# Layers of the tower spread between the table picks of two steps, and ids laid in gapped runs from the third block on

**Profile.** How to read it: one execution, slowest core, us unless ns; L and a number is a source line. 1 busy time by engine, 2 the same in 40 slices (tenths; PEclk the granted TensorE clock), 3 DMA queues, 4 the chain that set the end, 5 groups by cost and what they waited for, 6 DMA issues and landing times.

```text
span 387.5 us, 14067 instructions
## 1 busy us (share of the span) xinstructions
PE 339.1 (88%) x6290; PEld 320.3 (83%) x6290; DVE 241.6 (62%) x471; ACT 154.1 (40%) x262; POOL 270.5 (70%) x274
## 2 busy tenths in 40 slices
PE   0687887769999999999999997999999999987876
PEld 0686787659999998999899887899998988976866
DVE  3799469817955794568775684568864685432021
ACT  2451453222453335324453335323552335324334
POOL 6887777777777777777777777777777777770010
PEclk9998998968999999999999999999999999998699
DMA  6995344354423444326332534226432532151310
GB/s 179 247 239 114 101 111 141 96 179 153 112 63 71 158 113 122 70 57 201 98 93 65 190 86 115 71 58 207 105 89 62 197 83 56 53 203 43 147 32 1
DMA packets 33925, 44.39 MB, mean 115 GB/s; under 512 B 19051, under 2 KB 25832, under 8 KB 33866
## 3 DMA queue, kind: packets, MB, share of 16 engines
q1 hardware_dynamic: 24314, 25.95, 23.1%
q0 software_dynamic: 8512, 17.31, 16.2%
q10 hardware_dynamic: 1040, 0.24, 0.3%
HBM read 32.98 MB, written 10.49 MB: 112 GB/s over the span
## 4 chain that ended last, share of the span: by engine, by line
PE 65%; SPq 9%; DMA 8%; DVE 7%; issue 6%; ACT 5%; ACTq 0%
PE p_pick L463 30%; PE p_gram L482 13%; PE p_mlp L488 9%; SPq L260 8%; PE p_mlp L509 6%; PE p_turn L439 4%; DMA work<-in_tbl 4%; DVE onehot L819 3%; DVE parts L825 3%; DMA work<-in_dense_t 2%; DMA gram_dram<-work 2%; PE p_mlp L525 2%; ACT emb_t L641 1%; PE p_turn L509 1%; ACT work L666 1%
## 5 line engine op out<-in xcount | busy, mean ns | idle before, releaser
L396 POOL DMA_INDIRECT emb<-in_tbl,idx x262 | 267.2, 1020 | 80.7 <-issue 76.8
L819 DVE TENSOR_SCALAR onehot<-ids_wide,row_no 125x512 fp32r<-125x512 uint16 (+2 forms) x382 | 200.0, 574 | 62.1 <-PE p_pick L463 57.8
L463 PE MATMUL p_pick<-onehot,parts 125*128 125x256 f32 x1248 | 169.6, 292 | 23.2 <-DVE parts L825 17.8
L463 PEld LDWEIGHTS p_pick<-onehot,parts 125*128 125x128 f32 x1248 | 157.8, 196 | 25.9 <-issue 18.1
L641 ACT ACTIVATE emb_t<-p_pick 128x512 f32<-128x512 f32 (+1 forms) x46 | 39.9, 867 | 80.9 <-PE p_pick L463 80.9
L482 PE MATMUL p_gram<-emb_t 128*27 128x27 f32 x4096 | 60.0, 196 | 11.5 <-issue 4.2
L482 PEld LDWEIGHTS p_gram<-emb_t 128*27 128x27 f32 x4096 | 49.0, 107 | 24.1 <-issue 14.5
L647 ACT ACTIVATE emb_t<-p_turn 128x512 f32<-128x512 f32 x60 | 43.7, 732 | 32.4 <-PE p_turn L439 32.2
L439 PE MATMUL p_turn<-ident,emb 128*128 128x128 f32 x256 | 39.3, 280 | 0.5 <-ACT emb_t L647 0.5
L488 PE MATMUL p_mlp<-z_parts,w_parts 117*128 117x256 f32 (+2 forms) x252 | 35.9, 300 | 3.2 <-DVE z_parts L836 2.7
L488 PEld LDWEIGHTS p_mlp<-z_parts,w_parts 117*128 117x128 f32 (+2 forms) x252 | 33.3, 204 | 4.2 <-DVE z_parts L836 3.3
(11 more groups left out here) (39 smaller groups left out, 97.4 us busy)
## 6 DMA issues: line engine op xcount, KB each, us to landing
gram_dram<-work SPq DMA_DIRECT2D x8, 864.0 KB
work<-in_tbl SPq DMA_DIRECT2D x9, 480.0 KB
emb<-in_tbl,idx POOLq DMA_INDIRECT x262, 2.8
gram_dram<-work SPq DMA_DIRECT2D x8, 416.0 KB, 4.5
ids_wide<-in_ids_p SPq DMA_DIRECT2D x24, 128.2 KB, 3.6
work<-gram_dram SPq DMA_DIRECT2D x84, 29.2 KB
ids_wide<-in_ids_p SPq DMA_DIRECT2D x15, 129.0 KB
emb<-in_tbl SPq DMA_DIRECT2D x2, 480.0 KB
```

What stands on the lines that cost most here:

```text
L396: pool.indirect_dma_start(emb[:, h, slot], None, tables[f], bass.IndirectOffsetOnAxis(idx[:, b, h, at:at + 1], 0),).then_inc(landed, 16)
L463: last = pe.matmul(p_pick[w % 2][:, cols], rows, onehot[:, hot, cols], start=c == 0 and part == 0 and n == tables_of(w)[0], stop=c == CHUN ...
L819: dve.tensor_scalar(onehot[:, made % ONEHOTS, 0:runs * run], ids, row_no[0:ROWS, number:number + 1], None, ALU.is_equal)\
```

**Old kernel.**

| what | value |
|---|---|
| median of 3 runs | 391.7 us (387.4 to 394.48) |
| profiled execution | 389.47 us, its span 387.5 us |
| TensorE busy (granted clock 0.965 on average) | 339.1 us, 88% of the span |
| VectorE busy | 241.6 us, 62% |
| ScalarE busy | 154.1 us, 40% |
| GpSimd busy | 270.5 us, 70% |
| TensorE's share of the chain that ended last | 65% |
| of it, picks (L463) | 30% |
| of it, Gram products (L482) | 13% |
| waits of TensorE between 90 and 343 us, all that are listed | 2.7 us for z, 1.0 us in grams, 0.8 us in layer 2 |

**Task.**

```python
e = jnp.stack([tbl_f[ids[:, f]] for f in range(27)], axis=1)   # 2048 samples x 27 features x 128
x = jnp.einsum('bfd,bgd->bfg', e, e)
z = x[:, tril_i, tril_j].reshape(2048, -1)                     # 351 pairs below the diagonal
h = jnp.concatenate([z, dense_ctx], axis=1)                    # + 16 dense columns = 367
h = jnp.maximum(h @ W_top1 + b_top1, 0.0)                      # 367 x 512
h = jnp.maximum(h @ W_top2 + b_top2, 0.0)                      # 512 x 256
y = h @ W_top3                                                 # 256 x 1
```

**Patch.** On TensorE layer 1 of block b - 1 is cut into its four parts of 128 hidden units, each put between picks late in the step; each of its products with a chunk of z waits for that chunk alone. Layer 2 (in two halves, now with the hidden part as the outer loop) and layer 3 of a block run in the step after, between picks of banks 1 and 2. The Gram products and the turns also stand at other places of the step. ScalarE's and VectorE's orders follow. The ids of the picked features lie in one run for blocks 0 and 1 (before: banks 0 to 2 of every block) and in three runs with a gap of one element from block 2 on (before: banks 3 to 5 of every block).

```diff
--- before.py
+++ after.py
@@ -39,7 +39,8 @@
 ONEHOTS = 5
 
 
-IDS = [(1, 2 * BLOCK, 0)] * 3 + [(3, 171, 1)] * 2 + [(3, 87, 5)]
+PLAIN = [(1, 2 * BLOCK, 0)] * 5 + [(1, BLOCK, 0)]
+RUNS = [(3, 171, 1)] * 5 + [(3, 87, 5)]
 IDS_WIDE = 3 * (171 + 1)
 IDS_LAST = 3 * (87 + 1)
 IDS_ALL = (PBANKS - 1) * IDS_WIDE + IDS_LAST
@@ -85,6 +86,10 @@
                 i, j = max(i, j), min(i, j)
                 rows.append(i * (i - 1) // 2 + j)
     return rows
+
+
+def ids_of(b, w):
+    return PLAIN[w] if b < 2 else RUNS[w]
 
 
 def row_of(place, p):
@@ -264,7 +269,7 @@
         @block.sync
         def _(sp):
             def load_wide(b, w):
-                runs, run, _ = IDS[w]
+                runs, run, _ = ids_of(b, w)
                 n = runs * (run + 1)
                 sp.dma_start(ids_wide[:, w * IDS_WIDE:w * IDS_WIDE + n], ids_p[b:b + 1, w, 0:n].broadcast_to([P, n]))\
                     .then_inc(wide_in[w], 16)
@@ -493,7 +498,6 @@
             def layer1(b, parts_of_h1):
                 if b == 0:
                     pe.wait_ge(weight_split, W_PIECES)
-                pe.wait_ge(z_split, (b + 1) * ZCHUNKS)
                 for n in parts_of_h1:
                     if n == 0:
 
@@ -501,6 +505,8 @@
                     elif n >= 2:
                         pe.wait_ge(hid1_out, b * N1 + (n - 1))
                     for c in range(ZCHUNKS):
+                        if n == 0:
+                            pe.wait_ge(z_split, b * ZCHUNKS + c + 1)
                         last = product1(p_mlp[n % 2], n, c)
                     last.then_inc(sum1_done, 1)
 
@@ -511,12 +517,13 @@
                                      stop=n == N1 - 1 and wp == 1)
                 return last
 
-            def layer2(b):
+            def layer2(b, parts_of_h1):
                 pe.wait_ge(hid1_split, (b + 1) * N1)
-                for m in range(N2):
-                    for n in range(N1):
+                for n in parts_of_h1:
+                    for m in range(N2):
                         last = product2(p_mlp[m], m, n)
-                    last.then_inc(sum2_done, 1)
+                        if n == N1 - 1:
+                            last.then_inc(sum2_done, 1)
 
             def layer3(b):
                 pe.wait_ge(hid2_out, (b + 1) * N2)
@@ -552,40 +559,56 @@
                 grams(0, 3)
 
             def step(b):
+
+
                 turn(b, 0, 0)
                 pick(b + 1, 0, early)
                 if b > 1:
                     grams(b - 1, 3)
+                pick(b + 1, 0, late)
                 turn(b, 0, 1)
-                pick(b + 1, 0, late)
+                if b > 1:
+                    layer2(b - 2, range(0, 2))
+                pick(b + 1, 1, early)
                 turn(b, 0, 2)
-                pick(b + 1, 1, early)
+                if b > 1:
+                    layer2(b - 2, range(2, N1))
+                pick(b + 1, 1, late)
                 turn(b, 0, 3)
-                pick(b + 1, 1, late)
-                pick(b + 1, 2)
+                pick(b + 1, 2, early)
+                if b > 1:
+                    layer3(b - 2)
+                pick(b + 1, 2, late)
+                grams(b, 0)
                 turn(b, 1, 0)
                 pick(b + 1, 3, early)
+                pick(b + 1, 3, late)
+                layer1(b - 1, [0])
                 turn(b, 1, 1)
-                grams(b, 0)
-                pick(b + 1, 3, late)
-                layer1(b - 1, range(0, 2))
+                grams(b, 1)
+                pick(b + 1, 4, range(0, 2))
+                layer1(b - 1, [1])
+                pick(b + 1, 4, range(2, 4))
                 turn(b, 1, 2)
-                layer1(b - 1, range(2, N1))
-                grams(b, 1)
-                pick(b + 1, 4, early)
+                pick(b + 1, 4, range(4, 6))
+                layer1(b - 1, [2])
+                pick(b + 1, 4, range(6, SMALL))
                 turn(b, 1, 3)
-                pick(b + 1, 4, late)
+                pick(b + 1, 5, range(0, 3))
                 grams(b, 2)
-                layer2(b - 1)
+                pick(b + 1, 5, range(3, 6))
+                layer1(b - 1, [3])
+                pick(b + 1, 5, range(6, LARGE))
                 if b == LAST - 1:
                     grams(b, 3)
-                pick(b + 1, 5, ahead)
-                layer3(b - 1)
-                pick(b + 1, 5, rest)
 
             def last_step():
-                for g in range(GROUPS):
-                    turn(LAST, 0, g)
+                turn(LAST, 0, 0)
+                layer2(LAST - 2, range(N1))
+                turn(LAST, 0, 1)
+                layer3(LAST - 2)
+                turn(LAST, 0, 2)
+                turn(LAST, 0, 3)
                 grams(LAST, 0)
                 turn(LAST, 1, 0)
                 turn(LAST, 1, 1)
@@ -595,7 +618,7 @@
                 grams(LAST, 2)
                 grams(LAST, 3)
                 layer1(LAST - 1, range(N1))
-                layer2(LAST - 1)
+                layer2(LAST - 1, range(N1))
                 layer3(LAST - 1)
 
             def last_layers():
@@ -742,34 +765,37 @@
                 copy_turned(b, 0, 0)
                 if b > 1:
                     copy_gram(b - 1, 3)
+                copy_picked(b + 1, 0)
                 copy_turned(b, 0, 1)
-                copy_picked(b + 1, 0)
                 copy_turned(b, 0, 2)
+                if b > 1:
+                    layer2_out(b - 2, 0)
+                    layer2_out(b - 2, 1)
+                copy_picked(b + 1, 1)
                 copy_turned(b, 0, 3)
-                copy_picked(b + 1, 1)
                 copy_picked(b + 1, 2)
+                copy_gram(b, 0)
                 copy_turned(b, 1, 0)
-                copy_turned(b, 1, 1)
                 high_of_z(b - 1)
-                copy_gram(b, 0)
                 copy_picked(b + 1, 3)
                 layer1_out(b - 1, 0)
+                copy_turned(b, 1, 1)
+                copy_gram(b, 1)
                 layer1_out(b - 1, 1)
                 copy_turned(b, 1, 2)
                 layer1_out(b - 1, 2)
+                copy_picked(b + 1, 4)
+                copy_turned(b, 1, 3)
+                copy_gram(b, 2)
                 layer1_out(b - 1, 3)
-                copy_gram(b, 1)
-                copy_turned(b, 1, 3)
-                copy_picked(b + 1, 4)
-                copy_gram(b, 2)
-                layer2_out(b - 1, 0)
-                layer2_out(b - 1, 1)
+                copy_picked(b + 1, 5)
                 if b == LAST - 1:
                     copy_gram(b, 3)
-                copy_picked(b + 1, 5)
 
             def last_step():
                 copy_turned(LAST, 0, 0)
+                layer2_out(LAST - 2, 0)
+                layer2_out(LAST - 2, 1)
                 copy_turned(LAST, 0, 2)
                 act.wait_ge(z_split, (LAST - 1) * ZCHUNKS)
                 act.wait_ge(gram_stored, LAST * 16)
@@ -836,8 +862,8 @@
                     dve.tensor_tensor(z_parts[0:ZK[c], 1, c], z[0:ZK[c], c],
                                       z_parts[0:ZK[c], 0, c].bitcast(f32), ALU.subtract).then_inc(z_split, 1)
 
-            def low_of_hid1(b):
-                for n in range(N1):
+            def low_of_hid1(b, parts_of_h1):
+                for n in parts_of_h1:
                     dve.wait_ge(hid1_high, b * N1 + (n + 1))
                     dve.tensor_tensor(hid1_parts[:, 1, n], hid[:, n % 2], hid1_parts[:, 0, n].bitcast(f32),
                                       ALU.subtract).then_inc(hid1_split, 1)
@@ -883,26 +909,37 @@
                 low_of_weight(4)
 
             def step(b):
-                for w in range(3):
-                    make(b + 1, w, all_of[w])
-                make(b + 1, 3, all_of[3])
+                make(b + 1, 0, range(2))
+                if b > 1:
+                    low_of_hid1(b - 2, [3])
+                make(b + 1, 0, range(2, SMALL))
+                make(b + 1, 1, all_of[1])
+                make(b + 1, 2, all_of[2])
+                make(b + 1, 3, range(3))
+                if b > 1:
+                    copy_y(b - 2)
+                make(b + 1, 3, range(3, SMALL))
                 low_of_z(b - 1)
-                make(b + 1, 4, early)
-                low_of_hid1(b - 1)
-                make(b + 1, 4, late)
-                make(b + 1, 5, range(LARGE - 1))
-                copy_y(b - 1)
-                make(b + 1, 5, range(LARGE - 1, LARGE))
+                make(b + 1, 4, range(6))
+                low_of_hid1(b - 1, [0])
+                make(b + 1, 4, range(6, SMALL))
+                low_of_hid1(b - 1, [1])
+                make(b + 1, 5, range(4))
+                low_of_hid1(b - 1, [2])
+                make(b + 1, 5, range(4, LARGE))
 
             def last_step():
-                for h in range(HALVES):
-                    copy_odd(h, 1)
-                    copy_odd(h, 3)
+                low_of_hid1(LAST - 2, [3])
+                copy_odd(0, 1)
+                copy_y(LAST - 2)
+                copy_odd(0, 3)
```

(16 more changed lines are left out.)

**Estimate beforehand.** The prediction took TensorE to set the pace, so only its waits could go: 391.7 - 6 (spread) - 1.5 (start) - 0.7 (end) = 383.5 us, 8 times in 10 between 377 and 390.

**After the run.** New time over old: 0.9908, so faster.

| | before | after |
|---|---|---|
| median | 390.79 us (20 runs) | 387.21 us (20 runs) |
| ratio, 95% interval | 1 | 0.9908 [0.9882, 0.9934] |
| span of the profiled execution | 387.5 us | 384.8 us |
| first turn of block 1 begins | 84.17 us | 80.67 us |
| first turn of the last block begins | 343.55 us | 338.44 us |

The kernel became 0.9% faster, 3.6 us by the medians; 8.2 us had been forecast.

The account below looks back on a forecast made before the run.

Parts of the forecast that it names:

- VectorE at 35 of 42 us stays below TensorE's pace: Full steps: 24 more gapped one-hots cost VectorE 5.6 us a step, raising it from 29 to about 35 of 42 us.
- The way to a loss that the forecast named: VectorE stands at late splits, picks wait some 2 us a step, time ends near 400 us; slower by over 2%: 0.08.
- The spread gets back some 6 us in six steps: Layers' waits for z and the split hidden layer: spreading regains some 1.0 of 1.5 us a step, 6 us in six.
- The floor of 41.3 us a step: TensorE's work in an undisturbed step, about 41.3 us, set against the measured average step of 42.86 us.
- TensorE sets the pace: Between 90 and 300 us TensorE is busy 39.2 to 41.4 of 42 us, GpSimd's gathers 32; only waits can go.
- The plain start gives 1 to 2 us: Start: four one-hots on the chain take 2.62 us gapped, 2.0 plain; plain ids of two blocks save 1 to 2 us.
- The end wins little: Last step takes over some 4 us of layers 2 and 3, partly hidden by its waits; 0.7 us in the sum.

**Why the gain was less than half of what was forecast.**

The main cause: the gapped ids of the later blocks slow TensorE's own steps by some 6 us in all, and the forecast had put this at nothing. From the first turn of block 1 to that of the last block TensorE took 257.8 us in the kernel after, and 251.8 us with the same order of work but plain ids in banks 0 to 2 of the later blocks. The three traces of the new order with the gaps lie at 256.6 to 258.9 us, the three without them at 251.1 to 251.8. In time, with 12 of the 262 gathers left out in both, the kernel with plain ids in these banks took 381.63 us (ratio 0.9812) and the one with gaps 386.93 us (0.9847): the same way, but the intervals of the ratios overlap.

Plain ids in those banks don't bring the 6 us back, because a second limit stands close behind: GpSimd, which had been read as idle for a quarter of its time. Its 262 gathers run in an unbroken row to about 346 us, and the last turns can't begin before the last rows land. In the trace of the kernel after they waited for none: the last gather began at 345.2 us, and in three other traces a turn that waited for the last rows began 2.5 us after that gather, so I estimate the rows to have been there at 347.7 us, 3 us before the last two turns at 350.83 us. With plain ids in banks 0 to 2 the last gather began at 352.0 us. TensorE, which reached the last block 9.4 us earlier than before the change (some 4 us of that by layers moved past this point), then stood 5.6 us for rows: 391.2 us, ratio 0.9998. The same kernel without the 12 gathers fell to 0.9812; the kernel before without the same 12 took 391.21 us, ratio 1.0014. So the gathers hold the kernel with the plain later ids, and not the old one. Whether they also hold back the kernel after the times don't tell: without the 12 its ratio was 0.9847, with an interval from 0.9781 to 0.9914, against 0.9908 from 0.9882 to 0.9934 with all of them. In the trace without them TensorE came to the last block at 339.3 us, no earlier than the 338.4 us with all gathers.

What the measured 3.6 us are made of can be read from the two profiles, whose spans differ by 2.7 us. The first turn of block 1 came 3.5 us earlier. The stretch from there to the last block became only 1.6 us shorter, although some 4 us of layers had left it. The rest, into which they moved, became 2.4 us longer. So the start won, and the end hid a part of the moved layers; the full steps, where 6 us had been forecast, won nothing. Point by point:

- VectorE at 35 of 42 us stays below TensorE's pace, so that the gapped ids cost nothing: this is the step that failed. VectorE's busy time was forecast well (34.5 us in the first stretch), but an average below TensorE's pace did not keep it from setting the pace for part of a step. In the step of block 1 the layers that are spread in later steps are still missing, 29 gapped one-hots follow each other without a stop in 19.08 us, and the step takes 42.5 us where plain ids give 39.5. The other 3 us lie in the five steps after it. TensorE's waits show no single line for them; by its busy time, at the same count of instructions, picks took 124.1 us there instead of 122.9 and Gram products 38.3 instead of 36.9, and why stays open. The way to a loss that the forecast named, in which picks wait some 2 us a step for VectorE and the time ends near 400 us, had the right engine; by the stretches it cost about 1 us a step.
- The spread gets back some 6 us in six steps: too large even without the gaps. From the first turn of block 1 to that of the last, three traces of the old order average (259.38 + 260.64 + 255.78) / 3 = 258.6 us, three of the new order with plain later ids 251.4; with the 4 us that were only moved, I estimate the spread to be worth about 3 us, and the traces of the old order are 5 us apart. The floor of 41.3 us a step was the busy time in stretches of 42 us, while the least disturbed step of before, from one first turn to the next, took 211.42 - 169.43 = 41.99 us. And not all of the rest was waits of the layers: the profile listed 2.7 us of waits for z between 90 and 343 us; these went.
- TensorE sets the pace, with GpSimd's gathers at 32 of 42 us, so what TensorE's waits lose can be won back: true for the kernel before, and by its trace for the kernel after, but only up to GpSimd's end. The 32 us were 32 gathers with 0.30 us of issue ahead of each; by the count of gathers they took 41.1 us of a step of 42 to 43. The page before held it: 76.8 us of idle time put down to issue, none of which another engine can fill or end.
- The plain start gives 1 to 2 us: too small for the start itself. The first turn of block 1 came at 80.1 to 82.4 us in six traces with it and at 84.1 to 84.6 us in three without, about 3 us on average. But the gathers run longer beside plain one-hots. With the plain start alone 66 gathers instead of 69 were done in the first 100 us, the last one began 3.6 us later, and the kernel took 390.89 us, ratio 0.9983.
- The end wins little: about so. The last block's stretch took 46.36 instead of 43.95 us, with some 4 us of layers moved into it, so some 1.6 us won where 0.7 had been put.

With the gaps of banks 0 to 2 gone and the gathers thinned out the ratio fell to 0.9812, some 7 us, which is close to the forecast, but by other terms: more from the start, less from the spread. That nearness is in part luck. The ids' layout moves the two engines against each other: plain ids help TensorE's steps and delay the gathers, gapped ones do the reverse.

**What to carry to other kernels.**

An engine whose average busy time stays below the pace of another can still set the pace for a part of a step: before making its instructions slower, look for the stretches in which it works without a stop and another engine takes each result as it comes. Before adding up waits on the busiest engine, count how long every other engine's row of work would take end to end, its fixed gaps between instructions included: an engine at 70% busy whose idle time is "issue" ahead of each instruction is full. A gain on the first engine is worth only the distance to the second one's end, and a kernel that thins out the second one's work, tried on the old and on the new order, shows whether that end has been reached. A layout that makes one engine's instruction slower can still pay where it makes another engine's faster, but then it has to be judged where each of the two is late.

**What the runs showed of the hardware.**

A gather of 128 rows by GpSimd took 0.94 us with 0.30 us ahead of it when VectorE made gapped one-hots, 1.18 and 1.28 us beside plain ones in the stretch shown, and up to 2.32 us in the start, where VectorE makes plain ones and splits tables; over a kernel the mean went from 1007 ns (240 gapped one-hots of 312 two-table ones) to 1033 ns (96 of 312). The gapped one-hot took 741 ns by the profile, but 29 in a row took 19.08 us, 0.66 us each, so that successive ones overlap. Some gaps of TensorE of 0.2 to 2.3 us are put down to issue alone, in all kernels and mostly in or shortly after rows of Gram products; no run here took them apart.
